# A macaron block (FFN, attention, FFN): another order of the work in an FFN tile, with the routing one step earlier

## The diff under test

The work of an FFN tile is put in another order; no piece is added or dropped. TensorE makes the logits of the next tile behind the first gate and up product. ScalarE copies them in step 0 (step 1 in the first tile of the second FFN), applies the routing's silu in step 2 (3), takes the means and variances ahead of the high part of h, and takes the next input but one in step 7, not 8. VectorE does the routing in steps 0 to 4, the residual in step 5, the scaling in step 6, the turn in step 7. The stores of finished tiles go out behind the first six broadcasts, not ahead of them all. Two x loads and the load of the attention weights are issued ahead of all routing. The last two turns go to other buffers, and the last one is done in the first attention batch, with the loads of the last rows moved to match.

```diff
-            def comb_rows(T, q, first=0, base=0, ahead=True, swap=None):
+            def comb_rows(T, q, first=0, base=0, ahead=True, swap=None, store_behind=None):
                 for g, (j0, j1) in enumerate(COMB_PAIRS):
+                    if g == SWAP_GROUP and store_behind is not None:
+                        store_behind(T - 2, (T - 2) % RING)
...
             def ffn_first():
                 for T in range(2, TILES):
-                    store_x1(T - 2, (T - 2) % RING)
-                    comb_rows(T, T % 2, 0, 0, T + 2 < TILES, 0 if T == TILES - 1 else None)
+                    comb_rows(T, T % 2, 0, 0, T + 2 < TILES, 0 if T == TILES - 1 else None, store_x1)
...
                 for T in range(TURN_AHEAD, TILES):
                     write_x2(T, turned[T % 2])
-                    store(TILES + T - RING, T % RING)
-                    comb_rows(TILES + T - 2, T % 2, 0, TILES)
+                    comb_rows(TILES + T - 2, T % 2, 0, TILES, True, None, store)
...
# ScalarE, a tile
-                    if j == 1 and not start and not last:
+                    if start and j == 3:
                         ffn_logitsT(T + 1, base)
-                    if j == UNITS - 1 and ahead:
+                    if j >= NB and j < PAIRS and (t is None or t + TURN_AHEAD < TILES):
+                        if j == NB and not base:
+                            act.wait_ge(x_next[q], 16 * (2 * turn + c // 2 + 1))
+                        (ffn_means if j < NB + 2 else ffn_vars)(T + TURN_AHEAD, T + TURN_AHEAD - base, q, j % 2, base)
+                    if j == (PAIRS if start else PAIRS - 1) and ahead:
                         ffn_xh(T + 2, q, base)
                     if j >= (2 if start else 1):
                         ffn_h_hi(T, q, j - 1)
                     elif not first:
                         ffn_h_hi(T - 1, 1 - q, UNITS - 1)
-                    if j == 3 and not last:
-                        if start:
-                            ffn_logitsT(T + 1, base)
+                    if j == (1 if first else 0) and not start and not last:
+                        ffn_logitsT(T + 1, base)
+                    if j == (3 if first else 2) and not last:
                         ffn_gsilu(T + 1)
...
# VectorE, a tile (the order before: weighted and h of steps 0 and 1; logits_turn; weighted 2; logit0; h 2;
# away0, logit; weighted 3; recip; h 3; score, bias; weighted 4; max, take; h 4; mark, wsel, residual, wsum;
# weighted 5; rsum, comb; h 5; combT; weighted 6; turn; h 6; weighted 7; h 7; scale; h 8; xl)
+                for j in range(PAIRS):
+                    step = j - late
+                    ffn_weighted(T, q, j)
+                    if step == 1:
+                        ffn_logit0(N)
+                    elif step == 2:
+                        ffn_recip(N)
+                    elif step == 3:
+                        ffn_take(N)
+                        ffn_taken(N)
+                        ffn_mark(N)
+                    elif step == 4:
+                        ffn_rsum(N)
+                        ffn_comb(N)
+                    if j == NB + 2 and t + 2 < TILES:
+                        ffn_scale(T + 2, base)
+                    elif j == PAIRS - 1 and base and t + TURN_AHEAD < TILES:
+                        turn_x2(t + TURN_AHEAD, turned[q])
+                    elif j == PAIRS - 1 and not base and not first:
+                        ffn_turn(T - 1, back)
+                    ffn_h(T, q, j)
+                    if step == 0:
+                        ffn_logits_turn(N, base)
+                    elif step == 1:
+                        ffn_away0(N)
+                        ffn_logit(N)
+                    elif step == 2:
+                        ffn_score(N)
+                        ffn_bias(N)
+                        ffn_biased(N)
+                        ffn_max(N)
+                    elif step == 3:
+                        ffn_wsel(N)
+                        ffn_wsum(N)
+                    elif step == 4:
+                        ffn_combT(N, 1 - q, t + 3 < TILES, base)
+                    if j == NB + 1 and not first:
+                        residual(T - 1, back)
...
+                if t + 2 < TILES:
+                    ffn_xl(T + 2, q)
                 ffn_h(T, q, PAIRS)
-                if t is None or t + 2 < TILES:
-                    ffn_xl(T + 2, q)
...
# TensorE, ffn_up
-                if j == 1 and T_next is not None:
-                    ffn_logitsT(T_next, 1 - q)
                 if j < PAIRS:
...
+                if T_next is not None:
+                    ffn_logitsT(T_next, 1 - q)
```

More of the change, by code:

```diff
@@ L435, in load_x @@
                 sp.dma_start(X[:, tile_blocks(T), :], x_v[:, tile_blocks(T), :]).then_inc(x_next[q], 16)
+            load_x(RING, 0)
+            load_x(RING + 1, 1)
+            load(wqkv_f, wqkvT, attn_loaded)
             def store_x1(T, r):
@@ L476, in write_turned, with write_x1_rows @@
                 wait(sp, turn_written, TURN_DMAS * n)
-            def write_x1_rows(T, q):
+            def write_x1_rows(T, src):
                 write_turned(T)
@@ L482, in write_x1_rows @@
                     sp.dma_start(x1_rows[bass.ds(T, 1), G * a:G * (a + 1), :].rearrange("t r (i x) -> (t i) r x", i=NB),
-                                 turned[q][:, a * P:(a + 1) * P]).then_inc(turn_written, 16)
+                                 src[:, a * P:(a + 1) * P]).then_inc(turn_written, 16)
             def load_x1_rows(b):
@@ L506, in ffn_first @@
                 comb_rows(0, 0, SPREAD)
-                load_x(RING, 0)
-                load(wqkv_f, wqkvT, attn_loaded)
                 comb_rows(1, 1)
-                load_x(RING + 1, 1)
                 for T in range(2, TILES):
-                    store_x1(T - 2, (T - 2) % RING)
-                    comb_rows(T, T % 2, 0, 0, T + 2 < TILES, 0 if T == TILES - 1 else None)
+                    comb_rows(T, T % 2, 0, 0, T + 2 < TILES, 0 if T == TILES - 1 else None, store_x1)
                     if T + 4 < TILES:
@@ L528, in ffn_first @@
                         swap_halves(0, 1)
-                    write_x1_rows(T - 2, T % 2)
+                    write_x1_rows(T - 2, turned[T % 2])
                 store_x1(TILES - 2, RING - 2)
                 swap_halves(0, 2)
-                write_x1_rows(TILES - 2, 0)
+                write_x1_rows(TILES - 2, a_turned[0])
                 swap_halves(0, 3)
                 store_x1(TILES - 1, RING - 1)
-                write_x1_rows(TILES - 1, 1)
             def ffn_second():
@@ L550, in ffn_second @@
                 for T in range(2 * TILES - 2, 2 * TILES):
-                    store(T - 2, T % 2)
-                    comb_rows(T, T % 2, 0, TILES, False)
+                    comb_rows(T, T % 2, 0, TILES, False, None, store)
                 store(2 * TILES - 2, 2)
@@ L578, in attn_batch @@
                 if isinstance(b, int) and b == 0:
+                    write_x1_rows(TILES - 1, a_turned[1])
                     load_x1_rows(B - 2)
-                    load_x1_rows(B - 1)
                     for r in range(RING):
@@ L596, in attn_batch @@
                 swap_halves(b + 1, 3)
+                if isinstance(b, int) and b == 0:
+                    load_x1_rows(B - 1)
                 if isinstance(b, int) and b >= B - 3:
@@ L1101, in attn_probT @@
                 if isinstance(b, int) and b == 0 and i == NB and c:
-                    act.wait_ge(turn_written, TURN_DMAS * TILES)
+                    act.wait_ge(turn_written, TURN_DMAS * (TILES - 2))
                 if c == 0 and i >= 2:
@@ L1387, in ffn_turn @@
                 turn_free(T)
-                nc.vector.transpose(turned[c % 2], xT[c]).then_inc(turn_done, 1)
+                dst = turned[c % 2] if T < TILES - 2 else a_turned[c % 2]
+                nc.vector.transpose(dst, xT[c]).then_inc(turn_done, 1)
             def turn_x2(T, dst):
@@ L1464, in ffn_tile @@
                     return
[L1465 to L1470, removed]
+                late = 1 if first else 0
+                if first:
                     ffn_stats(L, Lx, 1 - q)
                     ffn_stats_wait(L, base)
[L1473 to L1515, removed]
-                        turn_x2(t + TURN_AHEAD, turned[q])
[L1517 to L1523, removed]
@@ L1524, in ffn_tile @@
-                ffn_weighted(T, q, PAIRS - 1)
-                ffn_h(T, q, PAIRS - 1)
-                if t is None or t + 2 < TILES:
-                    ffn_scale(T + 2, base)
+                for j in range(PAIRS):
+                    step = j - late
+                    ffn_weighted(T, q, j)
+                    if j == 0 and first_batch == 0:
+                        attn_ln(0, 2)
+                    elif j == 0 and first:
+                        ffn_mv(L, 1 - q)
+                    if step == 1:
[12 more added lines that the diff above has]
+                    elif j == PAIRS - 1 and base and t + TURN_AHEAD < TILES:
+                        turn_x2(t + TURN_AHEAD, turned[q])
```

(24 more changed lines are left out.)

## What the kernel has to compute

```python
def ffn(x, gate_w, gate_b, w13, w2, w13_s, w2_s):      # 16 experts, 4 of them taken, inner width 64
    scores = sigmoid(x @ gate_w.T)
    _, idx = top_k(scores + gate_b, 4)
    w = take_along_axis(scores, idx); w = w / sum(w) * 2.5
    comb = zeros((rows, 16)).at[..., idx].add(w)
    y = sum over e of comb[:, e] * (silu_and_mul(x @ w13[e].T) @ w2[e].T)
    return y + silu_and_mul(x @ w13_s.T) @ w2_s.T

x = x + 0.5 * ffn(layernorm(x))
x = x + causal_attention(layernorm(x))                  # rotary q and k, one head of 128
x = x + 0.5 * ffn(layernorm(x))
```

## Baseline

| what | value |
|---|---|
| time, median of 3 runs (lowest, highest) | 866.39 us (864.98, 866.66) |
| the profiled execution: its time, its span | 868.04 us, 866.3 us |
| TensorE busy | 824.7 us, 95% of the span |
| VectorE busy | 731.8 us, 84% |
| ScalarE busy | 589.2 us, 68% |
| GpSimd busy | 612.4 us, 71% |
| granted TensorE clock, mean | 0.99 |
| moved by transfers | 140.82 MB, mean 163 GB/s |

### Its profile

How to read it: one execution, slowest core, us unless ns; L and a number is a source line. 1 busy time by engine, 2 the same in 40 slices (tenths; PEclk the granted TensorE clock), 3 DMA queues, 4 the chain that set the end, 5 groups by cost and what they waited for, 6 DMA issues and landing times. The chain is left out here.

```text
span 866.3 us, 15769 instructions
## 1 busy us (share of the span) xinstructions
PE 824.7 (95%) x4022; PEld 650.8 (75%) x4022; DVE 731.8 (84%) x2030; ACT 589.2 (68%) x1491; POOL 612.4 (71%) x560
## 2 busy tenths in 40 slices
PE   8899999999989899989999999999999999999998
PEld 7676777766766667789999999767777677777777
DVE  7788888888877798868888887789988889998876
ACT  5676666677765568656766776667777767776664
POOL 6676677667766568978888885377767777777664
PEclk9899999999999999999999999999999999999999
DMA  5667777666777666444444441555566667666544
GB/s 183 163 158 186 181 184 202 189 185 181 218 230 231 192 169 174 110 122 123 123 121 121 125 120 51 137 161 165 168 180 177 180 181 188 190 170 176 151 122 113
DMA packets 92153, 140.82 MB, mean 163 GB/s; under 512 B 9409, under 2 KB 38705, under 8 KB 91825
## 3 DMA queue, kind: packets, MB, share of 16 engines
q1 hardware_dynamic: 92080, 140.03, 58.6%
HBM read 112.67 MB, written 18.93 MB: 152 GB/s over the span
## 5 line engine op out<-in xcount | busy, mean ns | idle before, releaser
L628 POOL TENSOR_TENSOR h_l<-probT,h_h 128x512 fp32r<-128x512 f32 x254 | 327.8, 1294 | 179.3 <-ACT h_h L852 178.5
L1792 PE MATMUL bank<-xh,w_h 128*128 128x512 f32 x545 | 228.1, 419 | 28.9 <-DVE prob L1308 24.0
L852 ACT ACTIVATE h_h<-probT 128x512 fp32r<-128x512 f32 (+1 forms) x285 | 178.8, 627 | 107.0 <-DVE probT L1318 100.0
L1308 DVE TENSOR_TENSOR prob<-bank,qkT 128x512 f32<-128x512 f32 x252 | 172.4, 684 | 60.0 <-DMA qkT<-comb_rows 43.1
L1792 PE MATMUL bank<-xh,w_l 128*128 128x512 f32 x545 | 215.7, 396 | 0.0
L1792 PE MATMUL bank<-xl,w_h 128*128 128x512 f32 x545 | 215.3, 395 | 0.0
L1318 DVE TENSOR_TENSOR probT<-prob,bank 128x512 f32<-128x512 f32 x255 | 171.9, 674 | 15.5 <-POOL h_l L628 4.8
L1792 PEld LDWEIGHTS bank<-xh,w_h 128*128 128x128 f32 x545 | 103.1, 189 | 96.9 <-DVE prob L1308 41.2
L915 ACT ACTIVATE bank<-bank 128x512 f32<-128x512 f32 x252 | 145.9, 579 | 31.8 <-PE bank L1792 30.9
L1792 PEld LDWEIGHTS bank<-xh,w_l 128*128 128x128 f32 x545 | 103.1, 189 | 24.0
L1792 PEld LDWEIGHTS bank<-xl,w_h 128*128 128x128 f32 x545 | 103.4, 190 | 18.3
(11 more groups left out here) (142 smaller groups left out, 1333.9 us busy)
## 6 DMA issues: line engine op xcount, KB each, us to landing
qkT<-comb_rows SPq DMA_DIRECT2D x190, 256.0 KB, 5.2
qkT<-comb_rows SPq DMA_DIRECT2D x124, 128.0 KB, 3.0
rows<-comb_rows SPq DMA_DIRECT2D x28, 512.0 KB, 7.2
stage<-stage SPq DMA_DIRECT2D x64, 128.0 KB, 2.4
X<-in_x SPq DMA_DIRECT2D x16, 256.0 KB, 7.3
stage<-in_x_t SPq DMA_DIRECT2D x16, 256.0 KB, 7.5
x_t<-stage SPq DMA_DIRECT2D x16, 256.0 KB, 3.5
x_rows<-probT SPq DMA_DIRECT2D x64, 64.0 KB
```

Of the source, the lines that this page charges most:

```text
L628: nc.gpsimd.tensor_tensor(lo, f, hi.bitcast(F32), ALU.subtract).then_inc(done, 1)
L852: return nc.scalar.activation(dst, src, ACT.Copy)
L1308: nc.vector.tensor_tensor(weighted[j % 2], bank[:, G_BANK[(q + j) % 2], :], comb_b[q][:, j, :], ALU.mult).then_inc(weighted_done, 1)
L1792: return nc.tensor.matmul(dst, lhsT, rhs, start=start, stop=stop)
```

## Timing with the edit

The edit saved 2.9% of the run time.

The changed kernel takes 840.89 us (840.20 to 842.51), the kernel before 866.52 us in the same runs: 25.6 us less, a ratio of 0.9709 with a 95% interval of 0.969 to 0.9728.

What follows compares the result with a forecast made beforehand. TensorE was taken to bound both FFN phases, held up mostly by late routing weights. Gains of 18, 3 and 10 us against 3 us of new waits gave net 28 us, to 838 us, range 824 to 857.

Steps and rivals of the forecast that it cites:

- Tiles of 18.6 to 18.9 us beside a VectorE with 17.9 us of work in each and little slack: Tile time expected once broadcasts stop ending the first steps, with TensorE needing 18.1 us a tile.
- 10 us were forecast there: Second FFN: a gain of 10 us, from 14 tiles by 0.7 us.
- The first FFN: 18 us, and 3 more in its crowded last tiles: First FFN: 14 tiles by 1.3 us gain 18 us; last tiles, where row loads crowd the queue, 3 us.
- 3 us lost to waits at a scaling that stands two steps earlier: VectorE's scaling, now ahead of an h product, needs a centering whose x load queues behind a store: 3 us lost.
- a risk of 875 us by the same way: Late x load holds VectorE at step 6's scaling: 1.7 us more a tile, 28 tiles, about 875 us; slower: 0.09.

## Review

### Why the prediction was right, and where its terms were off

**The main cause.** The transpose of the next tile's routing weights (combT) stands a step earlier in the tile, the store no longer goes ahead of their write, and so the ten broadcasts of these weights start earlier: VectorE's waits for them fell from 43.1 us to 9.3, and the kernel from 866.5 us to 840.9. Delaying the transpose alone, by about 1.6 us a tile, brought it to 860.9 us, 0.9962 of before; delaying it by about 2.8 us, to 883.7; leaving it early but sending the store ahead of its write again, to 870.1. The second FFN shows it best, as no x load and no fall of the clock plays a part there: it took 254.2 us before, 243.0 changed, 253.5 with the transpose about 2.8 us later and everything else kept, and the waits for the broadcasts in it were 19.3 us, 1.0 and 16.6. In the first FFN the loads of x stand in the same queue behind the broadcasts, and what each of the two brought there is not separated.

**Predicted and measured.** 838 us was forecast, by this mechanism: late routing weights hold up TensorE, and an earlier transpose frees it. The sum was right within 3 us, partly by luck, as a gain that fell short in the first FFN was made up by a wait that never came and by parts that were not foreseen.

- *Tiles of 18.6 to 18.9 us beside a VectorE with 17.9 us of work in each and little slack.* In the second FFN they take 18.6 us; 10 us were forecast there and 11.2 measured between its first and last scaling, 13.7 if the stage is cut at the last step's h, which has hardly moved in the tile as the scaling has. VectorE didn't limit it: it was busy for about 16.7 us of a tile, while TensorE was busy for 129.7 of the last 130.0 us of that stage.
- *The first FFN: 18 us, and 3 more in its crowded last tiles.* This is the term that was mis-sized: it gained 11.4 us, or 9.1 by the last step's h. The prediction watched VectorE and the broadcasts and took no account of ScalarE, whose means of a later tile's rows now stand ahead of the high part of h and wait for an x load that the queue sends behind all broadcasts (19.5 us of such waits; before it was 29.6 us, with the next silu behind them). With that load sent ahead of the broadcasts the kernel took 832.95 us, and the first FFN 249.8 us, 20.0 less than before: the forecast of the first FFN fits a kernel with that load out of the way. Its last three tiles gained 1.5 us, not 3 (22.5, 22.4 and 22.7 us before, 21.5, 20.9 and 23.7 after).
- *3 us lost to waits at a scaling that stands two steps earlier, and a risk of 875 us by the same way.* The wait didn't come: VectorE's scaling waited for nothing. And the earlier scaling is no price but a condition: with the scaling and the split behind it put back, the kernel took 856.1 us, as the early logits need the next input in step 0, and without it TensorE stood idle 1.2 us in a tile. The change is a chain (scaling, then logits, routing, transpose, broadcasts), and the prediction priced one link of it as a cost. The risk was mis-added, too: 1.7 us more in each of 28 tiles gives about 886 us from 838, not 875.
- *Not foreseen:* 2.4 us up to the first scaling, where two x loads and the attention's weights are issued ahead of all routing, and 2.9 us between the FFNs, where the last turns moved. In the first attention batch the time from one of its own scalings to the next fell from 27.6 us to 24.0. That these parts of the change bring it was read from the stages and not tried by itself, and the clock is a rival in both: in the kernel before it stood at its lower level for some 7 us before the first scaling and for some 3 us in that attention batch, in the changed kernel in neither.

**What the runs with a late transpose don't say.** They are not the kernel before with one part missing. In the first FFN they come out worse than it (285.3 us against 269.8 with the transpose about 2.8 us later), in part because the means, moved ahead of the high part of h, make a late x load expensive, ScalarE having waited 40.0 us for x there, and in part because the clock fell to its lower level six times in that stage, and twice before. Of the 20 us that the first step of delay cost, 15 went away once the x load no longer depended on it, 2.6 of them in the second FFN, where no x load is sent; why is open. What the means' new place brings or costs by itself wasn't tried.

The Trainium skill, on the page "DMA: Bandwidth & Descriptors", section "Rules for kernel authors", advises to issue a transfer early and wait for its semaphore late. The trace agrees: the x load takes 7.3 us from issue to landing in the kernel before and in the changed one; issued some 10 us earlier in the tile (87.68 against 97.79) it took 2.9 us, ScalarE waited for none of these loads any more, and the kernel was 7.9 us faster (6.7 us if each is set against the kernel before on its own chip).

### What to carry to other kernels

In a pipeline whose stages hand data over through one queue in order, look for what is sent *last* in each round and who waits for it: a producer that comes early or late shifts everything behind it. Fill the queue's own waits (here the 2 us in which it waits for its write to land) with loads that depend on nothing. And when pieces of a tile move together, ask for each which other it makes possible before pricing it as a cost.

### What the runs showed of the hardware

The scaling, an operation of VectorE that reads two operands from SBUF, took 1.24 us in the kernel before and 0.69 in 11 of 14 tiles of the changed second FFN, with the same shapes. Timeline of the changed kernel, VectorE and then GpSimd in the same tile:

```profile
645.76 0.69 DVE L1196 TENSOR_TENSOR bank<-xn,rows 128x512 f32<-128x512 f32 x1
```

```profile
645.82 1.77 POOL L629 TENSOR_TENSOR h_l<-probT,h_h 128x512 fp32r<-128x512 f32 x1 [0.15 <-ACT h_h L853]
649.20 1.30 POOL L629 TENSOR_TENSOR h_l<-probT,h_h 128x512 fp32r<-128x512 f32 x1 [1.61 <-ACT h_h L853]
```

Here the scaling starts 0.06 us ahead of GpSimd's operation and takes 0.69 us, and GpSimd's takes 1.77 instead of 1.30. Where GpSimd was already at work (scaling at 109.62, GpSimd's pair from 108.99 on), the scaling took 1.24 us, and where GpSimd's second operation of a pair had only just begun (scaling at 775.74, the pair from 774.38 on, each half about 1.3 us) it took 1.73 us. The Trainium skill says as much on the page "SBUF — State Buffer", section "Who interferes with whom": a VectorE instruction with two SBUF inputs contends with a GpSimd instruction that reads SBUF, and the one that starts first keeps the shared ports. The trace agrees: whichever started second took 0.5 to 1.0 us longer. Moving the scaling two steps thus shifted this cost from VectorE to GpSimd in the second FFN. That the change gained time by it was not shown. In the first FFN the scaling stayed at 1.24 us in most tiles, and fell to 0.69 us there in the run with the x load ahead of the broadcasts.
